# GroupNorm on ScalarE, a LayerNorm factor in PSUM, and two PSUM banks for the spread row of B

## The diff under test

The small steps of a GroupNorm after its group sums, and the pass over the image, are done by ScalarE. ScalarE writes the factor of a LayerNorm to PSUM, and VectorE reads it there. PD has one bank and PBB two; a step uses bank n % 2. VectorE's product of a step is one instruction for each tile, and that of the second tile goes back to the bank of PBB it read. TensorE issues the matmul of B in the even slot, ahead of the other stages' work of that slot, and it waits for the scan of step n-2 instead of the product of step n-1. The scaling of k in layer 3 is done by ScalarE.

```diff
-        PBB = ctx.enter_context(nc.psum_tensor("PBB", [128, HALF], F32))
-        PD = ctx.enter_context(nc.psum_tensor("PD", [128, DT_T, HALF], F32))
+        PBB = ctx.enter_context(nc.psum_tensor("PBB", [128, 2, HALF], F32))
+        PD = ctx.enter_context(nc.psum_tensor("PD", [128, HALF], F32))
...
-        def gn_dve_scale(dve, tag, P):
-
-            chain = S(tag + "_chain")
-            dve.wait_ge(S(tag + "_groups"), 1)
-            nc.vector.tensor_copy(gn[:, 2:4], P[0:C, 0:2]).then_inc(chain, 1)
-            dve.wait_ge(chain, 3)
-            nc.vector.scalar_tensor_tensor(gn[:, 4:5], gn[:, 2:3], gn[:, 2:3], gn[:, 3:4], ALU.mult, ALU.subtract) \
-              .then_inc(chain, 1)
-            dve.wait_ge(chain, 4)
-            nc.vector.tensor_scalar(gn[:, 5:6], gn[:, 4:5], -1.0, EPS, ALU.mult, ALU.add).then_inc(chain, 1)
-            dve.wait_ge(S(tag + "_rstd"), 2)
-
-        def gn_act(act, tag):
-            act.wait_ge(S(tag + "_chain"), 5)
-            nc.scalar.activation(gn[:, 7:8], gn[:, 5:6], ACT.Ln).then_inc(S(tag + "_rstd"), 1)
-            act.wait_ge(S(tag + "_rstd"), 1)
-            nc.scalar.activation(gn[:, 6:7], gn[:, 7:8], ACT.Exp, scale=-0.5).then_inc(S(tag + "_rstd"), 1)
+        def gn_act(act, tag, P):
+
+            act.wait_ge(S(tag + "_groups"), 1)
+            nc.scalar.activation(gn[:, 2:3], P[0:C, 0:1], ACT.Square).then_inc(S(tag + "_rstd"), 1)
+            nc.scalar.activation(gn[:, 3:4], P[0:C, 1:2], ACT.Identity, bias=col("eps")).then_inc(S(tag + "_rstd"), 1)
+            nc.scalar.activation(gn[:, 4:5], P[0:C, 0:1], ACT.Identity, scale=-1.0).then_inc(S(tag + "_rstd"), 1)
+            act.wait_ge(S(tag + "_rstd"), 2)
+            nc.scalar.activation(gn[:, 5:6], gn[:, 2:3], ACT.Ln, scale=-1.0, bias=gn[:, 3:4]).then_inc(S(tag + "_rstd"), 1)
+            act.wait_ge(S(tag + "_rstd"), 4)
+            nc.scalar.activation(gn[:, 6:7], gn[:, 5:6], ACT.Exp, scale=-0.5).then_inc(S(tag + "_rstd"), 1)
+            act.wait_ge(S(tag + "_rstd"), 5)
+            nc.scalar.activation(gn[:, 7:8], gn[:, 4:5], ACT.Identity, scale=gn[:, 6:7]).then_inc(S(tag + "_rstd"), 1)
+            act.wait_ge(S(tag + "_rstd"), 6)
...
-                nc.scalar.activation(sq[:, half(k)], sq[:, half(k)], ACT.Exp, scale=-0.5).then_inc(S(tag + "_rstd"), 1)
+                nc.scalar.activation(P[0:C, half(k)], sq[:, half(k)], ACT.Exp, scale=-0.5).then_inc(S(tag + "_rstd"), 1)
...
-                    ins = nc.vector.tensor_tensor(to[:, half(k)], zc[:, half(k)], sq[:, half(k)], ALU.mult)
+                    ins = nc.vector.tensor_tensor(to[:, half(k)], zc[:, half(k)], P[0:C, half(k)], ALU.mult)
...
-            gn_act(act, "l1_gn")
+            gn_act(act, "l1_gn", PA)
+            nc.scalar.activation(xg[:], x_front[:], ACT.Identity, bias=gn[:, 7:8], scale=gn[:, 6:7]).then_inc(S("l1_x"), 1)
...
-            yield 2
-            gn_dve_scale(dve, "l1_gn", PA)
-            nc.vector.tensor_scalar(xg[:], x_front[:], gn[:, 2:3], gn[:, 6:7], ALU.subtract, ALU.mult).then_inc(S("l1_x"), 1)
...
-            if n:
-                pe.wait_ge(S("scan_dbx"), n)
-            nc.tensor.matmul(PBB[:], sel[:, s:s + 1].broadcast_to([C, 128]), bc_s[:, half(hf)], start=True, stop=True) \
+            if n > 1:
+                pe.wait_ge(S("scan_h"), n - 1)
+            nc.tensor.matmul(PBB[:, n % 2, :], sel[:, s:s + 1].broadcast_to([C, 128]), bc_s[:, half(hf)], start=True, stop=True) \
...
-            nc.vector.tensor_tensor(PD[:], u[:, :, half(hf)], PBB[:].unsqueeze(1).broadcast_to([128, DT_T, HALF]), ALU.mult) \
-              .then_inc(S("scan_dbx"), 1)
+            nc.vector.tensor_tensor(PD[:], u[:, 0, half(hf)], PBB[:, n % 2, :], ALU.mult).then_inc(S("scan_dbx"), 1)
+            nc.vector.tensor_tensor(PBB[:, n % 2, :], u[:, 1, half(hf)], PBB[:, n % 2, :], ALU.mult).then_inc(S("scan_dbx"), 1)
...
-            dve.wait_ge(S("scan_dbx"), n + 1)
...
+                dve.wait_ge(S("scan_dbx"), DT_T * n + t + 1)
...
-                ins = nc.vector.tensor_tensor_scan(hs[:, n % NH, t, :], da[:, n % NS, t, :], PD[:, t, :], start,
+                ins = nc.vector.tensor_tensor_scan(hs[:, n % NH, t, :], da[:, n % NS, t, :], PBB[:, n % 2, :] if t else PD[:], start,
...
-            if slot % 2:
+            if slot % 2 == 0:
                 if n + BC_AHEAD < STEPS:
                     scan_pe_bc(pe, n + BC_AHEAD)
+            else:
                 if 0 <= n - Y_LAG < STEPS:
                     scan_pe_y(pe, n - Y_LAG)
...
+                if b == 0:
+                    act.wait_ge(S("l3_rsum"), 1)
+                    nc.scalar.mul(ke, ke, s3[:, 5:6]).then_inc(S("l3_kn"), 1)
...
-            dve.wait_ge(S("l3_rsum"), 1)
-            nc.vector.tensor_scalar(ke, ke, s3[:, 5:6], None, ALU.mult).then_inc(S("l3_kn"), 1)
```

More of the change, by code:

```diff
@@ L356, in ln_act_rstd, with ln_dve_norm @@
                 act.wait_ge(S(tag + "_rstd"), k + 1)
-                nc.scalar.activation(sq[:, half(k)], sq[:, half(k)], ACT.Exp, scale=-0.5).then_inc(S(tag + "_rstd"), 1)
-        def ln_dve_norm(dve, tag, to, g=None):
+                nc.scalar.activation(P[0:C, half(k)], sq[:, half(k)], ACT.Exp, scale=-0.5).then_inc(S(tag + "_rstd"), 1)
+        def ln_dve_norm(dve, tag, P, to, g=None):
             for k in range(2):
@@ L362, in ln_dve_norm @@
                 if g is None:
-                    ins = nc.vector.tensor_tensor(to[:, half(k)], zc[:, half(k)], sq[:, half(k)], ALU.mult)
+                    ins = nc.vector.tensor_tensor(to[:, half(k)], zc[:, half(k)], P[0:C, half(k)], ALU.mult)
                 else:
-                    ins = nc.vector.scalar_tensor_tensor(to[:, half(k)], zc[:, half(k)], col(g), sq[:, half(k)], ALU.mult, ALU.mult)
+                    ins = nc.vector.scalar_tensor_tensor(to[:, half(k)], zc[:, half(k)], col(g), P[0:C, half(k)], ALU.mult, ALU.mult)
                 ins.then_inc(S(tag + "_normed"), 1)
@@ L462, in l0_act @@
             yield 2
-            gn_act(act, "l0_gn")
+            gn_act(act, "l0_gn", PA)
+            for m in range(M):
+                ins = nc.scalar.activation(by_window(xg, m), windows(x_front, m), ACT.Identity, bias=gn[:, 7:8], scale=gn[:, 6:7])
+            ins.then_inc(S("l0_x"), 1)
             yield 4
@@ L542, in l0_dve @@
             yield 29
-            ln_dve_norm(dve, "l0a", yT)
+            ln_dve_norm(dve, "l0a", PA, yT)
             yield 37
-            ln_dve_norm(dve, "l0b", zc, g="g2")
+            ln_dve_norm(dve, "l0b", PA, zc, g="g2")
             dve.wait_ge(S("l0b_normed"), 2)
@@ L579, in l1a_dve @@
             gn_dve_stats(dve, "l1_gn", x_front)
-            yield 2
-            gn_dve_scale(dve, "l1_gn", PA)
-            nc.vector.tensor_scalar(xg[:], x_front[:], gn[:, 2:3], gn[:, 6:7], ALU.subtract, ALU.mult).then_inc(S("l1_x"), 1)
             yield 7
-            ln_dve_norm(dve, "l1a", zc)
+            ln_dve_norm(dve, "l1a", PA, zc)
         def l1a_sync(sp, between):
@@ L922, in l1b_dve @@
             yield 4
-            ln_dve_norm(dve, "l1b", sq)
+            ln_dve_norm(dve, "l1b", PA, sq)
             yield 6
@@ L959, in l2_act @@
             yield 2
-            gn_act(act, "l2_gn")
+            gn_act(act, "l2_gn", PA)
+            nc.scalar.activation(xp[:, P2:P2 + H, P2:P2 + W], x_back[:].rearrange("c (h w) -> c h w", h=H), ACT.Identity,
+                                 bias=gn[:, 7:8], scale=gn[:, 6:7]).then_inc(S("l2_x"), 1)
             for b, (first, taps) in enumerate(FILTERS):
@@ L1009, in l2_dve @@
             gn_dve_stats(dve, "l2_gn", x_back)
[L1010 to L1014, removed]
             for t in range(R2):
                 yield 10 + 2 * t
+                if t == 0:
+                    dve.wait_ge(S("l2_x"), 1)
                 dy, dx = t // K2, t % K2
@@ L1121, in l3_act @@
             yield 2
-            gn_act(act, "l3_gn")
+            gn_act(act, "l3_gn", PA)
+            nc.scalar.activation(xg[:], x_back[:], ACT.Identity, bias=gn[:, 7:8], scale=gn[:, 6:7]).then_inc(S("l3_x"), 1)
             for n, (what, to) in enumerate([("l3_q", qp[:, 1:1 + H, 1:1 + W]), ("l3_k", ke.rearrange("c (h w) -> c h w", h=H))]):
@@ L1162, in l3_dve @@
             gn_dve_stats(dve, "l3_gn", x_back)
-            yield 2
-            gn_dve_scale(dve, "l3_gn", PA)
-            nc.vector.tensor_scalar(xg[:], x_back[:], gn[:, 2:3], gn[:, 6:7], ALU.subtract, ALU.mult).then_inc(S("l3_x"), 1)
             for n, what in enumerate(["l3_q", "l3_k"]):
```

## The program it belongs to

```python
x = x + L0(gn(x))   # window attention, LayerNorm, MLP with gelu, LayerNorm
x = x + L1(gn(x))   # LayerNorm, a Mamba block on 3 sequences of 32 channels, LayerNorm, projection
x = x + L2(gn(x))   # involution: 5x5 filters computed from the image
x = x + L3(gn(x))   # linear attention, then attention in a Fourier basis

def gn(v, G=32, eps=1e-05):     # groups of 3 channels
    return (g - mean(g)) / sqrt(var(g) + eps)
def layernorm(x): return (x - mu) * rsqrt(var + EPS) * g + b

# the Mamba block, for each of 1024 points, 256 inner channels d and 16 states s:
h = h * exp(dt_t[..., None] * A) + (dt_t * x_t)[..., None] * B_t[:, None, :]
y = einsum('nds,ns->nd', h, C_t)
```

## Baseline

| | value |
|---|---|
| measured, median of 3 | 18,130.66 us |
| profiled execution, its own time | 18,138.37 us |
| its span | 18,136.6 us |
| TensorE matmuls busy | 13,584.1 us (75%) |
| VectorE busy | 14,399.1 us (79%) |
| ScalarE busy | 8,834.3 us (49%) |
| GpSimd busy | 10,868.2 us (60%) |
| granted clock of TensorE over the span | 0.853 |
| VectorE L835, 128x512 from PSUM and SBUF | 743 ns each |
| VectorE L582, GroupNorm pass of layer 1 | 808 ns each |
| VectorE L1175, scaling of k in layer 3, moved too | 1,419 ns each |
| VectorE L325 and L330, small steps of a GroupNorm | 141 and 150 ns each |
| VectorE before a GroupNorm pass, waiting for ScalarE | 4.5 us for each of four layers in nine images |

### One profiled run, no edit

How to read it: one execution, slowest core, us unless ns; L and a number is a source line. 1 busy time by engine, 2 the same in 40 slices (tenths; PEclk the granted TensorE clock), 3 DMA queues, 4 the chain that set the end, 5 groups by cost and what they waited for, 6 DMA issues and landing times. The chain is left out here.

```text
span 18136.6 us, 142616 instructions
## 1 busy us (share of the span) xinstructions
PE 13584.1 (75%) x45110; PEld 5718.9 (32%) x45110; DVE 14399.1 (79%) x13816; ACT 8834.3 (49%) x13377; POOL 10868.2 (60%) x6179
## 2 busy tenths in 40 slices
PE   6777777777777777777777777777777777777776
PEld 2323233232333232332323332323323233323232
DVE  5788777888778888778887788887788877888875
ACT  4445444445444454545444444545454444445453
POOL 3666655666556666556665566665566655666655
PEclk8888888888888888888888888888888888888887
DMA  1121111212111211112121112111121211221111
GB/s 51 57 67 61 61 59 55 67 62 66 60 58 59 65 62 60 59 57 67 61 66 58 55 63 66 62 59 60 56 67 62 65 59 53 66 65 63 59 60 49
DMA packets 393170, 1099.24 MB, mean 61 GB/s; under 512 B 59507, under 2 KB 116597, under 8 KB 392231
## 3 DMA queue, kind: packets, MB, share of 16 engines
q1 hardware_dynamic: 392361, 1089.18, 18.5%
HBM read 930.35 MB, written 46.33 MB: 54 GB/s over the span
## 5 line engine op out<-in xcount | busy, mean ns | idle before, releaser
L823 POOL TENSOR_TENSOR hs<-hs,cc 128x1024 f32<-128x1024 f32 x3072 | 7312.5, 2381 | 3408.2 <-DVE hs L810 3284.1
L769 PE MATMUL PY<-hs,ident 128*128 128x512 f32 x12288 | 7111.8, 709 | 274.0 <-POOL hs L823 199.9
L787 ACT ACTIVATE da<-dt,neg_a 128x512 f32<-128x512 f32 x6144 | 4083.0, 714 | 6003.5 <-DVE hs L810 5139.5
L797 DVE TENSOR_TENSOR PD<-u,PBB 128x1024 f32<-128x1024 f32 x3072 | 3763.0, 1225 | 1387.0 <-PE PBB L759 1244.5
L810 DVE TENSOR_TENSOR_SCAN hs<-da,carry,PD 128x512 f32<-128x512 f32 x3072 | 3761.0, 1266 | 187.8 <-DVE PD L797 135.3
L810 DVE TENSOR_TENSOR_SCAN hs<-da,PD 128x512 f32<-128x512 f32 x3072 | 3575.1, 1205 | 138.0 <-ACT da L787 17.7
L769 PEld LDWEIGHTS PY<-hs,ident 128*128 128x128 f32 x12288 | 2720.0, 224 | 2739.5 <-issue 2186.3
L759 PE MATMUL PBB<-bc_s,sel 96*128 96x512 bf16 x3072 | 1348.0, 439 | 2529.4 <-DVE PD L797 2316.1
L819 POOL COPY carry<-hs 128x2 f32<-128x2 f32 x1536 | 340.8, 222 | 3405.2 <-DVE hs L810 3403.7
L759 PEld LDWEIGHTS PBB<-bc_s,sel 96*128 96x128 bf16 x3072 | 311.5, 101 | 4375.0 <-DVE PD L797 3500.7
L303 ACT ACT_TABLE_LOAD x293 | 375.9, 1283 | 966.7 <-issue 919.8
(11 more groups left out here) (210 smaller groups left out, 15424.7 us busy)
## 6 DMA issues: line engine op xcount, KB each, us to landing
cc<-c_rows SPq DMA_DIRECT2D x1536, 512.0 KB, 3.7
work<-f_rows SPq DMA_DIRECT2D x396, 256.0 KB, 4.0
work<-xp SPq DMA_DIRECT2D x396, 54.0 KB, 1.9
f_rows<-work SPq DMA_DIRECT2D x33, 416.0 KB
st<-xn SPq DMA_DIRECT2D x99, 128.0 KB, 2.4
x_back<-x_kept SPq DMA_DIRECT2D x33, 384.0 KB, 4.2
f_rows<-work SPq DMA_DIRECT2D x33, 384.0 KB
sq<-zc SPq DMA_DIRECT2D x396, 32.0 KB, 1.9
```

The costliest lines, as they stand in the source:

```text
L769: ins = nc.tensor.matmul(PY[:, t, :], ident[:], hs[:, n % NH, t, :], start=(s == 0), stop=(s == DS - 1))
L787: ins = nc.scalar.activation(da[:, n % NS, t, :], dt[:, t, half(hf)], ACT.Exp, scale=neg_a[:, t, s:s + 1])
L797: nc.vector.tensor_tensor(PD[:], u[:, :, half(hf)], PBB[:].unsqueeze(1).broadcast_to([128, DT_T, HALF]), ALU.mult) \
L823: nc.gpsimd.tensor_tensor(hs[:, n % NH], hs[:, n % NH], cc[:, q % NC, n % PER].unsqueeze(1).broadcast_to([128, DT_T, HALF]), ALU.mult).the ...
```

## A guess before measuring

The prediction took VectorE to bound the kernel everywhere: 18,131 - 720 + 366 - 110 - 400 = 17,267 us. Because some removed work sat beside waits that stay, it said 17,320 us, range 16,950 to 17,750.

## Timing with the edit

Run time went down by 3.9%.

The kernel after takes 17,475.21 us (median of 4 runs), beside 18,138.93 us for the kernel before on the same chip: 664 us less. The ratio of the mean times is 0.9609 with a 95% interval of 0.9533 to 0.9685; the medians give 0.9634. The difference, and the width of the interval, come from one run of the kernel before, 18,358.53 us, which lies 1.2% above the median.

The account below looks back on a forecast made before the run.

Parts of the forecast that it names:

- VectorE sets the pace everywhere: Whole kernel: VectorE bounds it; its scans wait for almost nothing, other idle time is mostly 1244.5 us waiting for B.
- Norms, 720 us: LayerNorm products reading PSUM and GroupNorm work moved to ScalarE: 22 us off VectorE per image, times 33, saves 720 us.
- The split costs 366 us and gives back 110: At the scan's product: two halves cost 1344 instead of 1225 ns, 366 us more; most of 135.3 us waiting returns.
- B found ready more often, 400 us: In the scan: B's matmul starts earlier, ahead of other stages' work, saving 400 of 1244.5 us of VectorE's waiting.
- The way to slower: Chance 0.05: halves cost 743 ns, adding 800 us; TensorE's lateness and ScalarE's longer GroupNorm chain hurt; about 18,300 us.

## Afterwards

### Why the prediction was right, and where it was not

The main cause of the measured 664 us is the work taken off VectorE by the norms: with that part alone the kernel took 17,703.35 us beside 18,137.19, 434 us less. The LayerNorm factor in PSUM is the larger half of it: alone it gave 252 us, with its products down from 2144 or 1635 ns to 667 to 680 ns. Of the 198 products concerned, 156 had taken 1.25 to 2.84 us, each of them in part beside a GpSimd instruction, and 42 had taken 0.67 to 0.70 us. The changed scan gave the other 228 us, and only beside the norms.

**VectorE sets the pace everywhere: only in part.** It held in the direction: of the 666 us between the two profiled spans, 625 are busy time of VectorE. It was said too that VectorE's idle time is mostly the wait for the row of B; that wait was 1244.5 of 3737.5 us, a third. And it failed where the prediction took VectorE's freed time for the kernel's time in every stage. Over one image, cut into three stretches, steps 0 to 40 of the scan fell from 239.1 to 222.1 us, steps 40 to 64 from 122.7 to 120.5, and steps 64 to 96 from 190.7 to 190.1, although VectorE's busy time in the last fell by 3.3 us. There VectorE waits mostly for TensorE's results, and less work meant more waiting: its idle time in that stretch rose from 45.1 to 47.8 us.

**Norms, 720 us: the removal was right, its worth was not.** VectorE's busy time fell by 665 us and the 69 us of waiting for ScalarE before the GroupNorm passes went with it, 734 us in all. The kernel gained 434. In the mean over 30 images of the kernel with the norms alone, steps 0 to 40 passed on 13.2 of 16.6 us of removed busy time, and steps 64 to 96 passed on 0.2 of 3.8. The LayerNorm factor passed on all of its 249 us of busy time; the remainder, mostly GroupNorm, removed 416 us of busy time and gave 182. All LayerNorms lie in steps 0 to 40, and so do the GroupNorm passes of the first three layers. The GroupNorm pass of the last layer and the scaling of k lie in steps 64 to 96, which gained almost nothing.

**The split costs 366 us and gives back 110: wrong in sign.** The price was made of durations, two halves of 672 ns against 1225 ns. The durations were nearly right (692 and 688 ns), but the second product starts 0.60 us after the first, and the scan 0.60 us after that, while before it started 1.36 us after the whole product. A step without other work between its instructions fell from 3.73 to 3.56 us. Where another instruction stood between product and scan the old gap was filled already, and there is nothing to win: that instruction starts 1.20 us after the first product, where it started 1.13 us after the whole one. With the split alone VectorE's busy time rose by 39 us, where 366 was predicted, and its idle time before the scans fell by 318 us, where 110 was predicted. Yet the kernel took 18,111.24 us beside 18,137.19, a gain of only 26 us, since the wait for B grew by 138 us and others grew too.

**B found ready more often, 400 us: the wait fell, the time by much less.** From the kernel with the new norms and the old scan to the kernel after, the wait for B fell from 1518.5 to 925.9 us, by 593 us. Five other kinds of wait rose from 1185.1 to 1674.9 us together, and the 142 us in which scans had waited for their product went. In all VectorE's whole idle time fell by 270 us (3966.8 to 3696.6), its busy time rose by 40, and the kernel gained 228. With the changed scan and the old norms the kernel was slower, 18,193.37 us beside 18,137.19, with the wait for B down to 972.5 us. With B's matmul put back behind the other stages' work, the wait for B was 491 us longer and the time only 44 us. An in-order TensorE that serves B first serves the other stages later: VectorE's wait for the attention's result was 317.1 us with B ahead of the other stages' work and 180.3 us with B behind it.

**The sum** was 17,320 us, a gain of 811 where 664 was measured. The total lay near the measured time in part by luck. The norms gave 434 us instead of 720, 286 too few. The three terms of the scan, 366 of cost against 110 and 400 of gain, were to give 144 us together; the changed scan gave 228 beside the new norms, 84 more, and cost 56 with the old ones. The 53 us between the terms' sum, 17,267, and the forecast were taken off without a term of their own.

**The way to slower did not come.** It needed halves of 743 ns and a TensorE held up by ScalarE's longer GroupNorm work. A half took 692 or 688 ns, and TensorE's waits for the GroupNorm passes rose only from 27.1 to 40.2 us in the whole span.

**TensorE's clock may have taken part.** In steps 0 to 40 of one image the clock was 0.84 before and 0.86 after, and TensorE's busy time for the same 796 matmuls fell from 185.87 to 182.15 us; a matmul at PY went from 709 to 700 ns over the span. No run held the clock fixed, so how much of the 17.0 us is due to this is open. Open too is why the changed scan costs 56 us with the old norms and gives 228 us with the new: with the old norms TensorE was busy longer than before the change (13,742.5 against 13,584.1 us) at a lower clock (0.849 against 0.853), but whether that is cause or consequence no run told.

### What to carry to other kernels

Price freed engine time stage by stage, since one engine's time can be worth nearly all in one stretch and nearly nothing in another. The idle share alone did not tell them apart here: VectorE was idle 22% of steps 0 to 40, which passed on 13.2 of 16.6 us, and 24% of steps 64 to 96, which passed on 0.2 of 3.8. Look at what the freed instruction's successors wait for. Price a split by start-to-start distances of neighbouring instructions, not by their lengths: here a product that did not depend on the one before it started before that one ended, and a scan that depended on the product before it started after its end. Do not count a fallen wait as a gain until the sum of all waits of that engine is compared.

### What the runs showed of the hardware

- Leaving out 5,376 of TensorE's 128x512 matmuls made the kernel 1.0% slower. The granted clock fell from 0.853 to 0.743, and each of the remaining matmuls took 815 instead of 709 ns.
- A VectorE scan that needs the product just before it started some 0.13 us after that one's end (8217.24 + 1.23 = 8218.47, scan at 8218.60), an independent product 0.09 us before the end (0.60 us into 0.69). The Trainium skill, "VectorE: DVE Perf Modes", section "The DRAIN you can't avoid", says that a semaphore after each instruction costs nothing extra. That speaks of raising one: here both products of a step raise one and start 0.60 us apart, while a wait for the instruction just before cost about 0.2 us.
- The same 96x512 product of VectorE took 2144 or 1635 ns on the mean with two operands in SBUF, and 667 to 678 ns with one in PSUM. GpSimd was busy 60% of the span. With both operands in SBUF single ones took from 0.67 to 2.84 us, and all 156 above 0.7 us ran in part beside a GpSimd instruction.
- A 96x1024 pass of VectorE from SBUF to SBUF took 808 ns where no GpSimd instruction ran beside it, and 2.2 us on the mean where one did.
- VectorE wrote a product over the PSUM bank that it read, at 688 ns, no dearer than into another bank (692 ns).
